# Attention's context product in float32 instead of three half-precision products

**Profiler page.** The page is one execution under the profiler, slowest core; times in us unless marked ns, Lnnn a source line. Parts: engine busy times, 40 slices in busy tenths (PEclk is TensorE's granted clock), DMA queues, the critical chain, the costliest instruction groups (busy, mean ns, idle before and its releaser), DMA issues. The chain is left out here.

```text
span 1253.1 us, 33481 instructions
## 1 busy us (share of the span) xinstructions
PE 1220.3 (97%) x12473; PEld 684.5 (55%) x12473; DVE 1065.1 (85%) x1967; ACT 885.5 (71%) x1586; POOL 992.1 (79%) x1218
## 2 busy tenths in 40 slices
PE   3999999999999999999999999999999999999998
PEld 0466666666666666666666644444444444444443
DVE  6789888888888998989999788787888878787875
ACT  4788877777777778787777666666667676667554
POOL 2788888888888999988888586868786877777665
PEclk7899999999999999999999999999999999999999
DMA  7455565665654655654565254444444444444442
GB/s 185 103 105 110 99 116 106 111 110 113 107 113 107 123 109 116 109 115 109 110 114 109 69 145 127 142 140 140 139 144 134 142 136 141 137 131 136 139 143 85
DMA packets 186863, 152.60 MB, mean 122 GB/s; under 512 B 104721, under 2 KB 143953, under 8 KB 186705
## 3 DMA queue, kind: packets, MB, share of 16 engines
q1 hardware_dynamic: 186704, 150.50, 50.6%
HBM read 80.16 MB, written 3.15 MB: 66 GB/s over the span
## 5 line engine op out<-in xcount | busy, mean ns | idle before, releaser
L1179 PE MATMUL bank<-arena 128*128 128x65 f16 (+2 forms) x12344 | 1210.0, 263 | 19.8 <-DVE arena L1059 7.1
L1179 PEld LDWEIGHTS bank<-arena 128*128 128x128 f16 (+1 forms) x12344 | 669.7, 98 | 547.5 <-issue 88.2
L570 POOL TENSOR_TENSOR arena<-arena 128x512 f16<-128x512 f32 x504 | 538.1, 1094 | 81.7 <-ACT arena L723 81.4
L608 POOL TENSOR_TENSOR arena<-arena 128x256 f16<-128x256 f32 x528 | 342.4, 676 | 131.8 <-ACT arena L784 126.8
L723 ACT ACTIVATE arena<-bank 128x512 f32<-128x512 f32 x512 | 291.7, 595 | 120.8 <-PE bank L1179 104.0
L1050 DVE TENSOR_REDUCE arena<-bank 128x2 f32<-128x1024 f32 x256 | 311.5, 1218 | 43.3 <-PE bank L1179 43.2
L784 ACT ACTIVATE arena<-arena 128x512 f16<-128x512 f32 x264 | 164.7, 624 | 96.8 <-DVE arena L1144 95.2
L1144 DVE TENSOR_TENSOR arena<-arena,bank 128x512 f32<-128x512 f32 x264 | 181.6, 688 | 59.1 <-ACT bank L779 36.2
L1136 DVE TENSOR_TENSOR arena<-arena,bank 128x512 f32<-128x512 f32 x256 | 173.8, 679 | 26.8 <-PE bank L1179 24.1
L779 ACT ACTIVATE bank<-bank 128x512 f32<-128x512 f32 x264 | 153.3, 581 | 56.7 <-PE bank L1179 56.2
L1059 DVE SCALAR_TENSOR_TENSOR arena<-bank,arena 128x512 f16<-128x512 f32 x128 | 95.3, 744 | 18.9 <-ACT arena L713 18.7
(11 more groups left out here) (106 smaller groups left out, 369.2 us busy)
## 6 DMA issues: line engine op xcount, KB each, us to landing
arena<-coef_rows SPq DMA_DIRECT2D x512, 128.0 KB, 2.9
arena<-arena SPq DMA_DIRECT2D x256, 128.0 KB, 2.4
arena<-arena SPq DMA_DIRECT2D x64, 256.0 KB, 3.1
arena<-in_L_attn_x SPq DMA_DIRECT2D x9, 256.0 KB, 3.5
arena<-in_L_ffn_Wg SPq DMA_DIRECT2D x32, 64.0 KB, 2.3
arena<-in_L_ffn_Wu SPq DMA_DIRECT2D x32, 64.0 KB, 2.2
arena<-in_L_ffn_Wd SPq DMA_DIRECT2D x32, 64.0 KB, 2.2
arena<-arena SPq DMA_TRANSPOSE x128, 3.4
```

What stands on the lines that cost most here:

```text
L570: last = pool.tensor_tensor(num_lo[:, u % 2, s, h, :], num[:, u % 2, s, h, :], num_hi[:, u % 2, s, h, :, 1], ALU.subtract)
L608: last = pool.tensor_tensor(hid_lo[:, r, at], hid[:, r, at], hid_hi[:, r, at], ALU.subtract)
L1179: return nc.tensor.matmul(out_, lhsT, rhs, start=start, stop=stop, skip_group_check=True)
```

**Starting point.**

| what | before |
|---|---|
| time, median of 3 runs | 1254.15 us (1254.11 to 1254.8) |
| profiled execution, span | 1253.1 us |
| TensorE (PE) busy | 1220.3 us, 97% |
| weight loads (PEld) busy | 684.5 us, 55% |
| VectorE (DVE) busy | 1065.1 us, 85% |
| ScalarE (ACT) busy | 885.5 us, 71% |
| GpSimd (POOL) busy | 992.1 us, 79% |
| of it the low parts of the numerators, L570, x504 | 538.1 us, 1094 ns each |
| VectorE's low parts of the values, L1110, x64 | 43.5 us, 679 ns each |

**Computes.**

```python
q = jnp.einsum('bsd,dhk->bshk', x, Wq) + bq
k = jnp.einsum('bsd,dhk->bshk', x, Wk) + bk
v = jnp.einsum('bsd,dhk->bshk', x, Wv) + bv
scores = jnp.einsum('bqhk,bshk->bhqs', q, k) * scale
attn = jax.nn.softmax(scores, axis=-1)
ctx = jnp.einsum('bhqs,bshk->bqhk', attn, v)
attn_out = jnp.einsum('bqhk,hkd->bqd', ctx, Wo) + bo
```

**Change tried.** The numerators stay whole: each `context` matmul takes 128x128 float32 numerators as the stationary operand and streams 65 float32 columns of the values, 8 matmuls in a call instead of 24 in the program. ScalarE's copy of the values out of PSUM now keeps them in float32. GpSimd's low parts of the numerators, VectorE's low parts of the values (and of the last pair's numerators) and their semaphores go; TensorE waits for ScalarE's exponentials and copies directly. The float32 values lie where the low numerators were.

```diff
-        v_hi = f16(take(2 * QT * 2 * (K + 1) // 2)).rearrange("p (r t h c) -> p r t h c", r=2, t=QT, h=2)
-        v_lo = f16(take(2 * QT * 2 * K // 2)).rearrange("p (r t h c) -> p r t h c", r=2, t=QT, h=2)
+        v_at = top[0]
+        take(2 * QT * 2 * (K + 1) // 2 + 2 * QT * 2 * K // 2)
...
-        num_hi = num_flat.bitcast(BF16).rearrange("p (r t h q w) -> p r t h q w", r=2, t=QT, h=2, w=2)
         numlo_at = top[0]
-        num_lo = f16(take(2 * QT * 2 * S // 2)).rearrange("p (r t h q) -> p r t h q", r=2, t=QT, h=2)
+        take(2 * QT * 2 * S // 2)
+        v_full = take(2 * QT * 2 * (K + 1), numlo_at + NT * 6).rearrange("p (r t h c) -> p r t h c", r=2, t=QT, h=2)
...
-                def lo(s):
-
-                    for h in range(2):
-                        pool.wait_ge(exp_done, 8 * p + 2 * s + h + 1)
-                        if s == 0 and h == 0:
-                            wait(pool, ctx_ps, 2 * (p - 2) + 2)
-                        last = pool.tensor_tensor(num_lo[:, u % 2, s, h, :], num[:, u % 2, s, h, :],
-                                                  num_hi[:, u % 2, s, h, :, 1], ALU.subtract)
-                    last.then_inc(lo_pool, 1)
...
-                            nc.scalar.activation(v_hi[:, u % 2, :, :, 0:K],
+                            nc.scalar.activation(v_full[:, u % 2, :, :, 0:K],
                                                  ps_proj.rearrange("p (t h c) -> p t h c", t=QT, h=2),
-                                                 ACT.Copy).then_inc(v_hi_done, 1)
+                                                 ACT.Copy).then_inc(v_done, 1)
...
-                        if valid(p):
-                            dve.wait_ge(v_hi_done, p + 1)
-                            nc.vector.tensor_tensor(v_lo[:, u % 2, :, :, :],
-                                                    ps_proj.rearrange("p (t h c) -> p t h c", t=QT, h=2),
-                                                    v_hi[:, u % 2, :, :, 0:K], ALU.subtract).then_inc(v_lo_done, 1)
...
                     if which == 0:
-                        wait(pe, v_lo_done, p)
+                        wait(pe, v_done, p)
...
                     if s == 0:
-                        pe.wait_ge(v_lo_done, p)
+                        pe.wait_ge(v_done, p)
...
                         if s == 0:
-                            if p == PAIRS:
-                                pe.wait_ge(lo_dve, 2 * k + 2)
-                            else:
-                                pe.wait_ge(lo_pool, 4 * (p - 1) + k + 1)
+                            pe.wait_ge(exp_done, 8 * (p - 1) + 2 * k + 2)
                         for q in (q0, q0 + 1):
                             qs = slice(q * P, (q + 1) * P)
-                            c = ps_ctx[:, q * P:q * P + K + 1]
-
-                            mm(c, num_hi[:, o, k, h, qs, 1], v_hi[:, o, k, h, :], k == 0 and q == 0, False)
-                            mm(c[:, 0:K], num_hi[:, o, k, h, qs, 1], v_lo[:, o, k, h, :], False, False)
-                            last = mm(c, num_lo[:, o, k, h, qs], v_hi[:, o, k, h, :], False, k == QT - 1)
+                            last = mm(ps_ctx[:, q * P:q * P + K + 1], num[:, o, k, h, qs], v_full[:, o, k, h, :],
+                                      k == 0 and q == 0, k == QT - 1)
```

More of the change, by code:

```diff
@@ L233, in layer @@
         v_proj = sem("v_proj")
-        v_hi_done = sem("v_hi_done")
-        v_lo_done = sem("v_lo_done")
+        v_done = sem("v_done")
         stacked = [sem("stacked0"), sem("stacked1")]
@@ L244, in layer @@
         exp_done = sem("exp_done")
-        lo_pool = sem("lo_pool")
         ctx_ps = sem("ctx_ps")
@@ L274, in layer @@
         route_step = sem("route_step")
-        lo_dve = sem("lo_dve")
         coef_out = sem("coef_out")
@@ L507, in _ @@
             pool.memset(row_scale, ROW_SCALE).then_inc(pool_const, 1)
-            pool.memset(v_hi[:, :, :, :, K:K + 1], 1.0).then_inc(pool_const, 1)
+            pool.memset(v_full[:, :, :, :, K:K + 1], 1.0).then_inc(pool_const, 1)
             pool.memset(half_pow, -0.5).then_inc(pool_const, 1)
@@ L590, in run @@
                 for s in range(4):
-                    if valid(p) and not (isinstance(p, int) and p == PAIRS - 1):
-                        lo(s)
                     if isinstance(p, int) and (p, s) == (ROUTE_0, 1):
@@ L1455, in _ @@
                 if k == 2:
-                    pe.wait_ge(v_lo_done, PAIRS)
+                    pe.wait_ge(v_done, PAIRS)
                 gate_up(0, 0, k)
```

**Effect.** Slower: a run takes 20.7% more time than it did.

| what | before | after |
|---|---|---|
| time, median | 1254.47 us (1254.11 to 1254.88) | 1514.19 us (1513.93 to 1514.28) |
| ratio after / before | | 1.2069, 95% interval 1.2051 to 1.2086 |
| profiled execution, span | 1253.1 us | 1512.4 us |

The kernel became 20.7% slower, 259.7 us. The page of the kernel after: busy time of each engine, then the busy tenths in 40 slices, each now about 38 us.

The account below looks back on a forecast made before the run. The prediction took TensorE to bound attention. The context product, 6.8 us a pair instead of 3.0, would add 3.8 us x 64 = 243 us to the 1254.47 us before, giving about 1497 us, range 1400 to 1530.

Parts of the forecast that it names:

- TensorE alone bounds attention: In attention, TensorE sets the pace at 10.57 us a pair; removing GpSimd's and VectorE's low parts is worth close to nothing.
- the cost of the new product: In the context product on TensorE, a pair has 64 float32 records 114 ns apart, against 96 records taking 3.0 us before.
- the load: In the context product, loading 128 stationary columns sets the float32 pace: 6.8 us a pair, about 1497 us.
- the stream: Rival in the context product: 65 streamed columns set the pace, 3.7 us a pair, 45 us lost, 1299 us; one in eight.
- a first load that hides under the matmul before: At each context call's start: some 0.1 us hidden, taking a pair's context from 7.2 to 6.8 us.
- the sum: Context product over attention's 64 pairs: 3.8 us more a pair, 243 us added, all on the path.

**Why the prediction was right.**

The main cause: each float32 matmul of the context product loads its 128 stationary columns into the array twice, and each load with its matmul takes 111.6 ns of TensorE, the engine that sets the pace. A pair has 64 of these instead of 96 half-precision records at 30.2 ns: 7.03 us against 2.90 us, which is 4.1 us x 64 = 264 us. Taking the subtractions off GpSimd and VectorE is worth 3.8 us, measured by itself in the kernel before. Measured in all: 259.7 us, from 1254.5 to 1514.2 us (ratio 1.2069, 1.2051 to 1.2086).

Point by point:

- The prediction held that TensorE alone bounds attention, so that GpSimd's 538 us and VectorE's 43.5 us of subtractions could go for close to nothing. Right: with these subtractions left out from the third pair on and the three half-precision matmuls kept, the kernel took 1250.68 us against 1254.5 us (ratio 0.9972, 0.9959 to 0.9984).
- It read the cost of the new product from the one float32 product in the old trace: 8 matmuls, 16 records, 114 ns apart by rounded rows. Right: 4096 records for 2048 matmuls, 111.6 ns apart, and by the start times the old product's records are 111.6 ns apart too.
- It had to say whether these 114 ns belonged to the 128 stationary columns or to the 128 streamed ones, since the change keeps the first and halves the second. It chose the load, from its duration: 191 ns against 98 ns in half precision. Right, and this is the step on which all hung; by the stream the time would have been 1299 us. The ground was thin, as the duration of a load record is not the pace: float32 loads of 192 ns start 111.6 ns apart, half-precision loads of 98 ns 30.2 ns apart. The runs show it. With 64 stationary columns the records were 58.3 ns apart (kernel time 1371.2 us), with 33 streamed columns instead of 65 they stayed at 111.6 ns (1529.9 us, some 51 of them at half the granted clock), and with both cuts they were at 58.3 ns again (1364.5 us). So the pace goes with the stationary columns, not with the stream and not with a fixed cost of a record. At the full clock of 2.4 GHz 111.6 ns are 268 cycles and 58.3 ns are 140: a little over two for each stationary column.
- One term was mis-sized. The prediction took off 0.1 us in each call for a first load that hides under the matmul before, and put a pair's context at 6.8 us. In the trace the mean over a call, ends included, is 109.9 ns against 111.6 ns inside: 16 x 1.7 = 27 ns are hidden, not 100; no row had given the 100. With that and the exact pace (111.6 ns, where the sum took 112 and the rows gave 114) it is 7.03 us, and with 2.90 instead of 3.0 us before, the sum comes to 264 us where the prediction had 243. Its time, 1497 us, was therefore 17 us short, inside its range of 1400 to 1530.

The Trainium skill, page "TensorE: Matmul & The Clock Gate", section "LDWEIGHTS (loading the stationary operand)", gives a weight load as its columns / 1.2 in ns; by that an estimate for 128 columns is 107 ns and for 64 columns 53 ns. The paces of the float32 records agree within 5 ns (111.6 and 58.3 ns), though the load records themselves last 192 and 137 ns. The next section of that page, "Weight-path perf modes — Fast Weight Load (FWL) and DoubleRow", says that a faster load is used for 128 columns of a type other than float32. The trace agrees in that half-precision records with 128 stationary columns run 30.2 ns apart, well under 107; that it is this mode which makes the difference was not isolated by a run here.

**What to carry to other kernels.**

Count the matmul and weight-load records that a float32 product leaves in a trace, and the pace at which they start, before trading split half-precision products for it: here three half-precision matmuls cost 3 x 30.2 = 91 ns and the one float32 matmul that replaced them 2 x 111.6 = 223 ns. Where few columns are streamed for each stationary tile, find out which of the two, load or stream, sets the pace, because only that one's size counts; a pass with 33 columns cost what one with 65 did. And work that is taken from engines which wait for the bounding one buys little, however long its rows are: 516 us of GpSimd's busy time were worth 3.8 us.

**What the runs showed of the hardware beyond that.**

- A change of the stationary operand's shape between neighbours can break the overlap of load and stream: with 64-column operands between 128-column ones, a 512-column matmul took 307 ns to the next start instead of 216, the first record of a call 108 instead of 58 and its last 155 instead of 58. The first 64-column load started 306 ns after the 512-column matmul ahead of it, where another 128-column load starts 1 to 2 ns after it. This cost 59 of the 62 us by which that kernel (1371.2 us) was slower than its pace alone would make it (3968 records, each 51.6 ns less than in the kernel after: some 1309 us). Operands of 64 partitions between those of 128 show the same in the kernel before: 310 ns from a 512-column matmul to the next start.
- The kernel with 33 streamed columns had the granted clock at its lower level (1.2 of 2.4 GHz) for some 51 us in all, 44 of them between 900 and 990 us, though TensorE had a record under way in all but 0.25 us of those 90 and all of the 40 before them; it came out 15.7 us slower than with 65 columns. With 33 streamed and 64 stationary columns the clock stayed up in the whole of attention. What made it fall was not tested.
- VectorE's subtraction of two SBUF operands for the context's low part (128x512, the median) took 967 ns before, 693 ns after, and 682 ns where only the low parts were left out: it had been slowed by GpSimd's work beside it, by some 280 ns. In the trace before, the two of the 64 with no GpSimd instruction beside them took 682 and 691 ns, and 58 of the other 62 took 946 ns or more. It lay off the path, and so bought no time.

```profile
L1104 DVE TENSOR_TENSOR arena<-arena x64: 680/967/1526, 67.3 to 728.7; 128x512 f16<-128x512 f32 x64
```

```profile
L1089 DVE TENSOR_TENSOR arena<-arena x64: 686/693/1125, 74.0 to 988.2; 128x512 f16<-128x512 f32 x64
```

These two are the rows of that one line (min/median/max ns), of the kernel before and of the kernel after.
